# Joint stack transfers, an earlier first batch, and GpSimd's early work in another order

## What was changed

Each stack row's q and k that come from parts written at the same time are loaded by one transfer (`stack_rows`), so a batch takes 16 transfers where it took 24, and the parts of q and k are put on other rows. The first batch's q and k projections follow its h at once; the second batch's transposes and projections, and the second modulation columns, move from the prologue into turn -1. The prologue takes nine chain steps where it took ten, and the end takes one more. GpSimd lays its pads first, makes the MLP weight parts before the third batch's h, and splits the second batch's q and k after that h. The first batch's shift transfer is issued by ScalarE's queue. A partition of x holds two neighbouring tokens of a sequence, in the loads and in the output.

```diff
-    Q_ROWS = [(0, 1, 2), (3, 4), (5,)]
-    K_ROWS = [(0, 3, 5), (1, 4), (2,)]
-    PROLOGUE_STEPS = 10
+    ROWS = [(0, 0), (0, 1), (1, 1), (1, 0), (0, 2), (2, 0)]
+    PROLOGUE_STEPS = 9
...
-        def stack_rows(eng, b, to, which, part, rows):
+        def stack_rows(eng, b, row, which=None):
...
-            for row in rows:
-                for e in range(2):
-                    at = 64 * e + D * row
-                    eng.dma_start(to[at:at + D, b % 3, :, :].rearrange("p h l -> p (h l)"), qkv[part, which, e]).then_inc(s("stacks_loaded"), 16)
+            for e in range(2):
+                at = 64 * e + D * row
+                if which is not None:
+                    eng.dma_start(qks[at:at + D, which, b % 3, :, :].rearrange("p h l -> p (h l)"), qkv[ROWS[row][which], which, e]).then_inc(s("stacks_loaded"), 16)
+                    continue
+                q, k = (qkv[ROWS[row][w], w, e] for w in range(2))
+                both = bass.AP(q.tensor, q.offset, [[2 * H2 * L, D], [k.offset - q.offset, 2], [1, H2 * L]])
+                eng.dma_start(qks[at:at + D, :, b % 3, :, :].rearrange("p w h l -> p w (h l)"), both).then_inc(s("stacks_loaded"), 16)
+        def stack_after(eng, b, part):
+
+            if part == 0:
+                stack_rows(eng, b, 0)
+                stack_rows(eng, b, 3, 1)
+                stack_rows(eng, b, 5, 1)
+            if part == 1:
+                stack_rows(eng, b, 1)
+                stack_rows(eng, b, 2)
+                stack_rows(eng, b, 3, 0)
+            if part == 2:
+                stack_rows(eng, b, 4)
...
+                    if t == 0 and n == 0:
+                        pe.wait_ge(s("ada_copied"), 4)
+                        pe.wait_ge(s("adaT_ready"), 3)
...
                     if t == -1:
+                        if n == 0:
+                            transpose_h(1, 6)
+                        if n == 1:
+                            pe.wait_ge(s("wstack_ready"), 4)
+                            qk("qk2", (2,), 1, 6)
                         if n == 2:
+                            qk("qk01", (0, 1), 1, 5)
+                        if n == 3:
                             values(1, 7)
                         if n == 4:
                             shift(0, 0, 5)
+                        if n == 7:
+                            modulation_columns(1)
...
-            without_reader(6)
+            without_reader(8)
...
-            without_reader(2)
+            modulation_columns(0)
+            transpose_h(0, 6)
             chain(range(0, 1))
-            modulation_columns(0)
+            qk("qk2", (2,), 0, 7)
+            qk("qk01", (0,), 0, 5, 0)
             chain(range(1, 2))
-            transpose_h(0, 6)
+            qk("qk01", (1,), 0, 5, 1)
             conditioning(0)
             conditioning(1)
             chain(range(2, 3))
-            qk("qk2", (2,), 0, 7)
-            qk("qk01", (0,), 0, 5, 0)
             chain(range(3, 4))
-            qk("qk01", (1,), 0, 5, 1)
             modulation_rests()
             chain(range(4, 5))
-            modulation_columns(1)
-            chain(range(5, 6))
             values(0, 7)
-            chain(range(6, 7))
-            transpose_h(1, 6)
-            chain(range(7, 8))
-            pe.wait_ge(s("wstack_ready"), 4)
-            qk("qk2", (2,), 1, 6)
-            chain(range(8, 9))
-            qk("qk01", (0, 1), 1, 5)
-            chain(range(9, 10))
+            chain(range(5, 9))
             pe.wait_ge(s("ones_ready"), 4)
             pe.wait_ge(s("msr_ready"), 1)
...
-            chain(mlp_steps(PAIRS, 2))
+            for i in range(2, 4):
+                chain(mlp_steps(PAIRS, i))
...
-            chain(range(0, 1))
             normalised()
             modulation_columns(0)
-            chain(range(1, 2))
+            chain(range(0, 1))
             last_channels()
             dve.wait_ge(s("x1_loaded"), 16)
             statistics(range(2, 4), "mv_ready")
+            rest_of("qk2", 0, 2, 1)
+            stack_of_weights()
+            chain(range(1, 2))
+            rest_of("qk01", 0, 0, 2)
+            split(0)
             batch_rows()
             chain(range(2, 3))
-            rest_of("qk2", 0, 2, 1)
-            chain(range(3, 4))
-            stack_of_weights()
-            rest_of("qk01", 0, 0, 2)
-            split(0)
-            chain(range(4, 5))
             dve.wait_ge(s("x2_loaded"), 16)
             statistics(range(4, 8), "mv_ready")
-            chain(range(5, 6))
-            modulation_columns(1)
+            chain(range(3, 4))
+            dve.wait_ge(s("msr_filled"), 1)
+            nc.vector.tensor_copy(msr[:, :, :, :].rearrange("p b i c -> p (b i c)"), ps[0][:, :]).then_inc(s("msr_ready"), 1)
             for k in range(2):
+                chain(range(4 + k, 5 + k))
                 statistics(range(8 + 4 * k, 12 + 4 * k), "mv_ready")
-                chain(range(6 + k, 7 + k))
-            chain(range(8, 10))
...
-            xv = x.rearrange("b (t p) c -> p (b t) c", p=128)
-            act.dma_start(xin[:, 0:2, :], xv[:, 0:2, :]).then_inc(s("x0_loaded"), 16)
+            xv = x.rearrange("b (p t) c -> p b t c", t=LT)
+            act.dma_start(xin[:, 0:LT, :], xv[:, 0, :, :]).then_inc(s("x0_loaded"), 16)
...
+                if b == 0:
+                    await_drain(act, f"nmT{hf}", b)
+                    if hf == 0:
+                        act.wait_ge(s("ks_ones"), 32)
+                    shift_rows(act, b, hf)
...
-            act.wait_ge(s("msr_filled"), 1)
-            nc.scalar.copy(msr[:, :, :, :].rearrange("p b i c -> p (b i c)"), ps[0][:, :]).then_inc(s("msr_ready"), 1)
-            first_k_stack(0)
+            act.wait_ge(s("part0_written"), 16)
+            stack_after(act, 0, 0)
+            act.wait_ge(s("part2_written"), 16)
-            first_k_stack(1)
-            first_k_stack(2)
-            evac_hT(1)
-            evac_qk("qk2", 1, 2, 1)
-            evac_qk("qk01", 1, 0, 2)
...
+            sp.dma_start(xin[:, LT:2 * LT, :], xv[:, 1, :, :]).then_inc(s("x1_loaded"), 16)
...
-            sp.dma_start(xin[:, 2:4, :], xv[:, 2:4, :]).then_inc(s("x1_loaded"), 16)
-            sp.dma_start(xin[:, 4:NT, :], xv[:, 4:NT, :]).then_inc(s("x2_loaded"), 16)
+            sp.dma_start(xin[:, 2 * LT:NT, :].rearrange("p (b t) c -> p b t c", t=LT), xv[:, 2:B, :, :]).then_inc(s("x2_loaded"), 16)
...
+                    if b == 0 and i == 0:
+                        continue
                     sp.wait_ge(s(f"part{i}_written"), 16 * b + 16)
-                    stack_rows(sp, b, qs, 0, i, Q_ROWS[i])
-                    if b:
-                        stack_rows(sp, b, ks, 1, i, K_ROWS[i])
+                    stack_after(sp, b, i)
+                    if b and i == 2:
+                        stack_rows(sp, b, 5, 0)
...
-                if real(t):
+                if t > 0:
...
-                    sp.dma_start(out[b].rearrange("(t p) c -> p t c", p=128), xin[:, LT * b:LT * b + LT, :]).then_inc(s("out_written"), 16)
+                    sp.dma_start(out[b].rearrange("(p t) c -> p t c", t=LT), xin[:, LT * b:LT * b + LT, :]).then_inc(s("out_written"), 16)
...
-                if n == 1:
-                    pool.wait_ge(s("msr_ready"), 1)
+
+            def last_parts(n):
+                b, which, slot = n % B, n // B, n % 2
...
-            pool.wait_ge(s("mv_ready"), 2)
-            deviations(slice(2, 4))
-            normalise(1)
-            split(1)
-            pool.wait_ge(s("mv_ready"), 3)
-            deviations(slice(4, 8))
-            normalise(2)
-            pool.wait_ge(s("mv_ready"), 5)
-            deviations(slice(8, NT))
-            weight_stack()
...
+            pool.wait_ge(s("mv_ready"), 2)
+            deviations(slice(2, 4))
+            normalise(1)
+            weight_stack()
+            pool.wait_ge(s("msr_ready"), 1)
+            last_parts(1)
+            pool.wait_ge(s("mv_ready"), 3)
+            deviations(slice(4, 8))
+            normalise(2)
+            last_parts(2)
+            split(1)
+            pool.wait_ge(s("mv_ready"), 5)
+            deviations(slice(8, NT))
```

More of the change, by code:

```diff
@@ L151, in cond_seq_program @@
         parts = sb("parts", [QC, 3, NQ, L], BF16)
-        qs = sb("qs", [128, 3, H2, L], BF16)
-        ks = sb("ks", [128, 3, H2, L], BF16)
+        qks = sb("qks", [128, 2, 3, H2, L], BF16)
+        qs, ks = qks[:, 0, :, :, :], qks[:, 1, :, :, :]
         ve = sb("ve", [128, 3, LT, H, 32])
@@ L236, in mlp_steps @@
             return range(at, at + 1) if at < CHAIN else range(0)
-        BASIS_TURN = (R + 1 - PROLOGUE_STEPS) // NS - 1
+        BASIS_TURN = (R - PROLOGUE_STEPS) // NS - 1
         ENTRIES = {(1, 0): 0, (1, 3): 1}
@@ L245, in cond_seq_program, with shift_rows @@
         assert len(SQUARES) == SQUARINGS
-        def stack_rows(eng, b, to, which, part, rows):
+        def stack_rows(eng, b, row, which=None):
             qkv = scr_qk.rearrange("t (k d e h) n -> t k e d (h n)", k=2, d=D, e=2)
```

(94 more changed lines are left out.)

## The computation

```python
ada = silu(c) @ W_ada + b_ada            # c: (8, 1, 144)
shift_msa, scale_msa, gate_msa, shift_mlp, scale_mlp, gate_mlp = split(ada, 6)
h = layernorm(x) * (1 + scale_msa) + shift_msa
q, k, v = split(h @ W_qkv + b_qkv)       # 16 heads of 9
x = x + gate_msa * (softmax(q @ k.T / 3) @ v @ W_proj + b_proj)
h = layernorm(x) * (1 + scale_mlp) + shift_mlp
x = x + gate_mlp * (gelu(h @ W_fc1 + b_fc1) @ W_fc2 + b_fc2)
U, _ = qr(P)                             # P: (144, 64)
R = expm(skew(silu(cond) @ W.T + b))     # (64, 64) for each sequence
z = x @ U
out = x + (z @ R - z) @ U.T
```

## Baseline

| quantity | value |
|---|---|
| time, median of 2 runs | 360.29 us (357.8 to 362.78) |
| profiled execution, its own time | 360.52 us |
| its span | 358.8 us |
| TensorE matmul busy | 289.6 us (81%) |
| VectorE busy | 226.6 us (63%) |
| ScalarE busy | 134.7 us (38%) |
| GpSimd busy | 122.8 us (34%) |
| granted TensorE clock, mean | 0.904 |
| first maxima / first scores start | 39.8 / 70.3 us |

### Profiler output for the unedited kernel

How to read it: one execution, slowest core, us unless ns; L and a number is a source line. 1 busy time by engine, 2 the same in 40 slices (tenths; PEclk the granted TensorE clock), 3 DMA queues, 4 the chain that set the end, 5 groups by cost and what they waited for, 6 DMA issues and landing times.

```text
span 358.8 us, 7335 instructions
## 1 busy us (share of the span) xinstructions
PE 289.6 (81%) x2614; PEld 178.5 (50%) x2614; DVE 226.6 (63%) x712; ACT 134.7 (38%) x240; POOL 122.8 (34%) x315
## 2 busy tenths in 40 slices
PE   7997560688998899899998879997688989698563
PEld 3454230344445455565655535645454646487452
DVE  3585580578787979989798898633433445633542
ACT  4112200447575455756465556651222222200100
POOL 5320689251606228262460623244551000000000
PEclk9999999969999899999999999999968989955555
DMA  7222231455553302323122000000000000000004
GB/s 202 72 77 74 63 94 52 139 158 164 151 137 76 93 11 66 90 53 89 32 74 64 1 3 3 3 2 2 0 2 0 1 2 0 2 0 1 0 0 133
DMA packets 21061, 19.60 MB, mean 55 GB/s; under 512 B 3547, under 2 KB 17565, under 8 KB 21025
## 3 DMA queue, kind: packets, MB, share of 16 engines
q1 hardware_dynamic: 18962, 15.73, 16.3%
q10 hardware_dynamic: 2063, 3.40, 3.1%
HBM read 14.06 MB, written 4.88 MB: 53 GB/s over the span
## 4 chain that ended last, share of the span: by engine, by line
PE 45%; DVE 26%; issue 10%; POOL 9%; SPq 4%; DMA 3%; ACT 2%; DVEq 0%; ACTq 0%; POOLq 0%
DVE nm L944 10%; PE m L648 8%; PE pst L263 4%; PE m L285 4%; PE m L480 3%; PE pst L373 3%; PE ps L630 3%; PE pst L630 3%; DMA wada_b<-in_w_ada_dram 2%; PE pst L264 2%; SPq L253 2%; PE ps L441 2%; DVE qst L783 2%; PE m L269 2%; DVE gm L748 2%
## 5 line engine op out<-in xcount | busy, mean ns | idle before, releaser
L944 DVE TENSOR_REDUCE nm<-ps 128x4 f32<-128x1024 f32 x64 | 78.0, 1218 | 30.7 <-PE ps L441 28.6
L1157 ACT ACTIVATE pex<-pst 128x1024 f32<-128x1024 f32 x64 | 65.6, 1025 | 44.2 <-PE pst L461 43.3
L777 DVE TENSOR_SCALAR pm<-m 64x1 f32<-64x1 f32 x64 | 13.7, 213 | 45.3 <-PE m L285 44.5
L441 PE MATMUL ps<-ks,qs 54*128 54x256 bf16 x256 | 27.3, 293 | 13.6 <-DVE nm L944 11.2
L480 PE MATMUL m<-pex,ve 128*32 128x256 f32 x512 | 35.6, 397 | 0.0
L1479 POOL TENSOR_TENSOR xin<-xin,res 128x288 f32<-128x288 f32 x16 | 12.7, 795 | 65.6 <-DVE res L973 65.6
L285 PE MATMUL m<-qst,ident 64*64 64x64 f32 (+42 forms) x128 | 21.0, 243 | 15.6 <-DVE qst L783 15.1
L263 PE MATMUL pst<-hTa,wqkv_a 128*96 128x256 f32 x46 | 18.5, 496 | 14.3 <-ACT hTr L1118 14.3
L285 PEld LDWEIGHTS m<-qst,ident 64*64 64x64 f32 x128 | 13.7, 150 | 31.3 <-DVE qst L783 23.3
L1458 POOL TENSOR_TENSOR qkr<-qk,parts 96x768 f32<-96x768 f32 x7 | 11.5, 1641 | 48.3 <-ACT parts L1131 36.2
L461 PE MATMUL pst<-qs,ks 56*128 56x256 bf16 x256 | 25.6, 277 | 0.7 <-DMA qs<-nmT 0.4
(11 more groups left out here) (245 smaller groups left out, 564.0 us busy)
## 6 DMA issues: line engine op xcount, KB each, us to landing
scr_qk<-parts SPq DMA_DIRECT2D x24, 144.0 KB, 2.0
qs<-scr_qk SPq DMA_DIRECT2D x96, 36.0 KB
ks<-scr_qk SPq DMA_DIRECT2D x84, 36.0 KB
wrT_a<-in_w_rot_dram ACTq DMA_DIRECT2D x8, 256.0 KB
gates<-scr_ada SPq DMA_DIRECT2D x2, 576.0 KB, 6.5
out_dram<-xin SPq DMA_DIRECT2D x8, 144.0 KB, 2.0
xin<-in_x_dram SPq DMA_DIRECT2D x1, 864.0 KB, 10.9
qs<-nmT SPq DMA_DIRECT2D x32, 4.0 KB
```

Source lines behind the costliest of these rows:

```text
L441: ins = mm(ps[e][:, L * i:L * i + L], qs[64 * e:64 * e + KS, b % 3, 2 * g + i, 128 * lt:128 * lt + 128], ks[64 * e:64 * e + KS, b % 3, 2 * ...
L944: nc.vector.tensor_reduce(nm[:, lt, :, 2 * g:2 * g + 2], ps2[:, :, :].rearrange("p e (h l) -> p e h l", h=2), AX.X, ALU.max, negate=True). ...
L1157: nc.scalar.activation(pex[:, n % 4, :, :], pst[0][:, :, :], ACT.Exp, scale=ATT_SCALE).then_inc(s("exp_done"), 1)
```

## Forecast, written ahead of the run

The prediction took the kernel up to turn 0 to be bound by a relay of waits, not an engine. Sum: 360.3 - 14 (stall and earlier maxima) - 2.5 (fewer issues) + 1.5 (chain step), about 345 us, range 336 to 354.

## Timing with the edit

New time over old: 1.0053, so slower.

The changed kernel takes 358.88 us (median of 34 runs, 356.57 to 361.32); the kernel before takes 358.25 us beside it (median of 33). The ratio is 1.0053, with a 95% interval of 1.003 to 1.0077: no gain, a small loss. The profiled execution took 359.33 us, with a span of 357.6 us and a mean granted clock of 0.929. Its span is shorter than that of the profile before (358.8 us) because the stretch after the last exponential took 127.6 us in that one profile; it took 123.4 us here and 123.3 to 125.3 us in the profiles of the six experiments.

A forecast was written before the change was run, and what follows sets the result against it.

The forecast's parts named there:

- The stall: Turn before the first scores: VectorE idles 12.4 us as h's evacuation waits for GpSimd's last pad; pads first removes it.
- that nets 14 us with the stall: Turn before the first scores: earlier first maxima and the removed 12.4 us wait together save an estimated 14 us.
- The first maxima: Moving batch 1's q and k out of the prologue brings the first score maxima from 39.82 us to near 35.
- The other side: Turn 0 waits for batch 1's stacks, late from a split some 6 us later: 355 us, within 2%, chance 0.12.
- Fewer issues: Turn 0's queue: eight fewer stack issues of about 0.32 us before the shift transfer save 2.5 us.
- The chain step: One chain step fewer in the prologue is one more in the tail, estimated to cost 1.5 us.

## Afterwards

### Why the prediction was wrong

**The main cause.** The change took away a stall of 12.4 us and put four shorter waits of TensorE in its place, 13.4 us together. It moved the second batch's q and k projections from the prologue into turn -1, the turn before the first exponentials, so this batch's first part leaves for DRAM at 44.4 us, where it left at 38.4. The loads of the rotation weights, nine transfers of 2.3 MB in all, start at 46.3 us, where they started at 47.2. The second batch's parts and stacks and the first batch's shift now travel beside them (six of the nine, 1.55 MB, are issued before the stacks land): the stacks land at 68.2 us, the shift takes 15.8 us, and the first exponential starts at 71.8 us, where it started at 70.7. The 272 KB load, onto 17 partitions, moved at 25 GB/s on 6.5% of the sixteen DMA engines in the kernel before; from 66 to 68 us the changed kernel's two queues together moved 24 GB/s on 6.4% of them while TensorE waited for the last stacks.

Three runs show this from both sides. With all nine loads issued between 26 and 39 us, the changed kernel's first exponential came at 59.0 us and it took 349.6 us. With a single 272 KB load of the nine issued earlier, the changed kernel took 351.2 us in place of 358.9 (0.9815 of before, 0.973 to 0.990). With only the pads moved first, and the projections left in the prologue, the kernel before took 350.2 us (0.979 of it, 0.971 to 0.987). No run puts the projections alone back into the changed kernel; that their move brought the stacks among the loads is read from the traces, where the first part leaves at 44.4 us with the change and at 37.8 us in the kernel before with only its pads moved.

**The stall.** That the wait for GpSimd's pads would go was right. That it was worth 12.4 us was not: it stood over another one. ScalarE's issue of a 256 KB load takes 6.6 us behind the 272 KB load, and h cannot be evacuated before 53.3 us. In the kernel before this issue took 6.07 us at 47.4 us, inside the stall, where it cost nothing. It was in the trace, and the prediction did not ask what else had been waiting there.

**The step that failed** is the estimate "that nets 14 us with the stall". It moved every later event earlier by the same amount and kept the transfers' durations as they were, with the loads priced at nothing. The first exponential came 1.1 us later, not 14 us earlier. The durations did not keep: the writes of parts, 2.1 us from issue to landing in the median between 30 and 75 us, took 5.8, and the first shift took 15.8 us, where the forecast had 2.70 us for such a transfer.

**The first maxima**, forecast near 35 us, came at 35.15. That term was right, and worth nothing by itself: turn 0 starts by transfers.

**The other side.** The prediction named late stacks of batch 1 as the way to no gain, at 355 us and a chance of 0.12. The mechanism was the right one, but it lacked its reason: not the split's 6 us alone, but the loads that it was moved beside. With all nine loads issued early and the split still late, the first exponential came 11.7 us earlier than in the kernel before (59.0 against 70.7 us), so most of the 14 us is there once the loads are out of the way.

**Fewer issues.** The eight issues saved were put at 2.5 us in turn 0, the first with exponentials. That turn went from 19.9 us (70.74 to 90.65) to 18.3 us (71.82 to 90.13), so 1.6 us, and the next one took 22.0 us in place of 21.3. No run has the joint transfers alone, and the granted clock from 70 to 90 us was 0.83 before and 1.00 after, so how much of the 1.6 us is theirs stays open.

**The chain step.** One step more in the tail was put at 1.5 us there. The tail did not grow, but the step less in the prologue set the basis norm 1.9 us later on GpSimd, ahead of a shift, and cost 2.9 us by the last exponential. With ten steps again the changed kernel took 357.0 us in place of 358.9. That is of the size of the net loss; its ratio to before, 0.986 to 1.002, leaves open how much of it.

The range and the chances failed with the 14 us: the price of a stall was taken as its length.

### What to carry to other kernels

A long stall is a shelter: before pricing its removal, list what else ran or waited inside it, transfers and held issues above all, and ask what the work behind it will meet when it comes earlier. When work is moved out of a prologue, follow its results to their last transfer, since a projection 6 us later can put its stacks beside loads that most of them used to precede. And a transfer onto a number of partitions such as 17 is worth a look at its rate, whatever its size.

### What the runs showed of the hardware

The load onto 17 partitions ran at 25 GB/s with 6.5% of the sixteen DMA engines busy, so on one engine, as far as these rows tell. By that rate its 272 KB need about 11 us, as an estimate; in the kernel before, ScalarE's queue fell silent at 62.7 us, 15 us after the load's issue. An issue behind it on the same queue held ScalarE for 5.18 to 6.59 us in the five traces where it stood there; with that load moved away the same issue took 0.36 us. The Trainium skill, "DMA: Bandwidth & Descriptors", section "Why a DMA increments its semaphore by 16 and not by 1", says that a transfer is spread over the largest number of engines, up to 16, that divides the slowest dimension of both sides, which for 17 is one. The trace agrees, with its 6.5%. The Trainium skill, same page, section "Issuing engines are not separate DMA queues", says that transfers of all issuers run on the same engines and interleave. The shift moved to SyncE's queue agrees: it still took 9.16 us. Why the issuing engine is held behind such a load, no run here isolates.

The granted clock did not decide these times. With all nine loads early its mean was 0.59 from 26 to 46 us and 0.61 from 46 to 60 us, mostly the lower level (1.2 GHz), where the changed kernel had 1.00, the upper level (2.4 GHz), from 20 to 72 us; the first exponential still came 12.8 us earlier.
